# Two mixture-of-experts stages: norm taken in by halves, three tiles of gate and up before the combine weights

### What does this kernel compute?

```python
def _L1_ffn_ref(h, gate_w, gu_w, dp_w, sh_gate_w, sh_up_w, sh_down_w, sh_gate1_w):
    x = h.reshape(Bb * Tt, Hh)
    logits = x @ gate_w.T
    topv, topi = jax.lax.top_k(logits, TOP_K)
    rw = jax.nn.softmax(topv.astype(jnp.float32), axis=-1).astype(x.dtype)
    W = jnp.zeros((N, E), x.dtype).at[jnp.arange(N)[:, None], topi].set(rw)
    gu = jnp.einsum('nh,eih->nei', x, gu_w)
    gate, up = (gu[..., :I], gu[..., I:])
    inter = jax.nn.silu(gate) * up
    inter_w = inter * W[:, :, None]
    out = jnp.einsum('nei,ehi->nh', inter_w, dp_w)
    sh_inter = jax.nn.silu(x @ sh_gate_w.T) * (x @ sh_up_w.T)
    out = out + jax.nn.sigmoid(x @ sh_gate1_w.T) * (sh_inter @ sh_down_w.T)
```

### Which lines change?

`layernorm` is no longer called for the two stages. `experts` does the norm itself, tokens 0 to 511 first, and the transposes, high and low parts and router products of that half run while the other half is normed; there is no barrier between norm and experts. Gate and up of rounds 0 to 5 (tiles 0 to 2) run before the combine weights are known: silu goes to `hp[r]`, VectorE multiplies it by up between the operations of the choice (`ahead`). When `cT` is there, TensorE spreads the rows of tiles 0 and 1 into the freed banks, tile 2's come through memory, and VectorE multiplies `hp[r]` by them; the down products of rounds 0 to 4 follow in a row. Tiles from 3 on run as before. At the end block 0 is transposed and added before the last down product of block 1, and the output is stored in four pieces instead of eight.

```diff
@@ TensorE
+                turned(0)
+                pe.wait_ge(s_rs, 1)
+                route(0, acc[0][0])
+                turned(1)
+                pe.wait_ge(s_wlo, 1)
+                gate_or_up(psG[0], 0, 0, tokens(0), s_g)
+                route(1, acc[0][1])
+                logits_back(0, acc[1][0])
+                gate_or_up(psU[0], 0, 1, tokens(0), s_u)
+                logits_back(1, acc[1][1])
+                for r in range(1, 2 * AHEAD):
+                    if r % 2 == 0:
+                        pe.wait_ge(s_wlo, r // 2 + 1)
+                    if r >= 2:
+                        pe.wait_ge(s_t, r - 1)
+                    gate_or_up(psG[r % 2], r // 2, 0, tokens(r % 2), s_g)
+                    gate_or_up(psU[r % 2], r // 2, 1, tokens(r % 2), s_u)
+                for half in range(2):
+                    combine_turned(half)
+                combine_spread(0, 0)
+                combine_spread(0, 1)
+                combine_spread(1, 0)
+                pe.wait_ge(s_le, 2)
+                drop(0)
+                combine_spread(1, 1)
+                for q in range(1, 2 * AHEAD - 1):
+                    drop(q)
...
+                def combine_spread(j, half):
+                    pe.wait_ge(s_sel, 1)
+                    pe.wait_ge(s_cte, half + 1)
+                    pe.wait_ge(s_t, 2 * AHEAD - 1 + half)
+                    pe.matmul((psG, psU)[j][half][:, :], sel[0:ROWS, j, :], cT[0:ROWS, tokens(half)],
+                              start=True, stop=True).then_inc(s_b0, 1)
...
+                def drop(q):
+                    down(q + 1, q // 2, q % 2, q < 2, False)
...
+                results(0)
                 down(2 * NT, LAST % 3, 1, False, True)
...
+                results(1)
@@ ScalarE
+                def silu(r):
+                    act.wait_ge(s_g, r + 1)
+                    act.activation(hp[r][:, :], psG[r % 2][:, :], ACT.Silu).then_inc(s_a, 1)
...
+                spread(0)
+                high(0)
+                spread(1)
+                split_hi(0, 0, 0)
                 act.wait_ge(s_z, 1)
...
+                logits_out(0)
+                high(1)
                 split_hi(1, 1, 0)
+                logits_out(1)
+                for half in range(2):
+                    logits_in(half)
+                silu(0)
+                silu(1)
                 act.wait_ge(s_e, 1)
-                act.activation(ex[:, :, :], ex[:, :, :], ACT.Exp).then_inc(s_e, 1)
+                last = act.activation(ex[:, :, :], ex[:, :, :], ACT.Exp)
...
+                split_hi(2, 2, 0)
+                for r in range(2, 2 * AHEAD):
+                    silu(r)
...
+                for r in range(2 * AHEAD):
+                    high_product(r // 2, r % 2)
+                    if r == 3:
+                        split_hi(3, 0, 1)
+                split_hi(4, 1, 1)
@@ VectorE
+                def ahead(r):
+                    dve.wait_ge(s_u, r + 1)
+                    dve.wait_ge(s_a, r + 1)
+                    dve.tensor_tensor(hp[r][:, :], hp[r][:, :], psU[r % 2][:, :], ALU.mult).then_inc(s_t, 1)
+
+                variances(0)
                 dve.wait_ge(s_r, 16)
                 link(dve.tensor_copy(rhi[:, :, :], rw[:, :, :]))
                 dve.tensor_tensor(rlo[:, :, :], rw[:, :, :], rhi[:, :, :].bitcast(F32), ALU.subtract).then_inc(s_rs, 1)
+                normalise(0)
+                variances(1)
+                low(0)
+                normalise(1)
+                low(1)
...
                 dve.tensor_tensor(ex[:, :, :], logits, wide(m8[:, :, 0:1]), ALU.subtract).then_inc(s_e, 1)
-
+                ahead(0)
                 dve.tensor_tensor(gt[:, :, :], logits, wide(kth), ALU.is_gt)
                 link(dve.tensor_tensor(eq[:, :, :], logits, wide(kth), ALU.is_equal))
+                ahead(1)
...
+                ahead(2)
...
+                ahead(3)
...
+                ahead(4)
+                last = dve.tensor_tensor(cmb[:, :, 0:E], ex[:, :, :], rsum[:, :].unsqueeze(2).broadcast_to([P, TILES, E]),
+                                         ALU.mult)
...
                 last.then_inc(s_c, 1)
+                ahead(5)
+                dve.wait_ge(s_t, 2 * AHEAD)
+                for r in range(2 * AHEAD):
+                    j, blk = r // 2, r % 2
+                    if j < 2:
+                        dve.wait_ge(s_b0, r + 1)
+                        share_of = (psG, psU)[j][blk][:, :]
+                    else:
+                        dve.wait_ge(s_cw[0], 32)
+                        share_of = cw[0][:, tokens(blk)]
+                    if r >= 2:
+                        dve.wait_ge(s_hlo, r - 1)
+                    dve.tensor_tensor(h[blk][:, :], hp[r][:, :], share_of, ALU.mult).then_inc(s_h, 1)
```

More of the change, by code:

```diff
@@ L1135, in _, with experts @@
                             dve.tensor_tensor(pbT[:, :], psT[0][:, 0:P], blockmask[:, :], ALU.mult).then_inc(s_ae, 1)
-def experts(nc, sems, name, X, xhi, xlo, ident, stream, router, cdram, E, K, NT, gated, out=None, s_out=None):
+def experts(nc, sems, name, X, ident, stream, router, cdram, E, K, NT, gated, out=None, s_out=None):
     with ExitStack() as ctx:
@@ L1165, in segments @@
             return [(p0 - j * P, p1 - j * P, min(p0 // share, E)) for p0, p1 in zip(cut, cut[1:])]
+        xn = sb("xn", [P, TILES, HID])
+        stats, mv = sb("stats", [P, TILES, 6]), sb("mv", [P, TILES, 2])
+        var, sd, r0, t0, rstd = (sb(n, [P, TILES]) for n in ("var", "sd", "root", "newton", "rstd"))
+        xhi, xlo = sb("xhi", [P, HC, TOK], F32R), sb("xlo", [P, HC, TOK], F32R)
         Wraw = [sb(f"Wraw{i}", [P, SW]) for i in range(3)]
@@ L1181, in experts @@
         h = [sb(f"h{i}", [P, BLK]) for i in range(2)]
+        hp = [sb(f"hp{i}", [P, BLK]) for i in range(2 * AHEAD)]
         hhi = [sb(f"hhi{i}", [P, BLK], F32R) for i in range(2)]
@@ L1193, in experts @@
                              "a", "t", "h", "hhi", "hlo", "d", "y", "ye", "yv", "tr", "x"))
-        s_lt, s_lte, s_b0 = sem("lt"), sem("lte"), sem("b0")
+        s_lt, s_lte, s_b0, s_ee, s_sel = (sem(n) for n in ("lt", "lte", "b0", "ee", "sel"))
+        s_var, s_sd, s_xn, s_xt, s_xhi, s_xlo = (sem(n) for n in ("var", "sd", "xn", "xt", "xhi", "xlo"))
         LAST = NT - 1
+        H = TILES // 2
+        tokens = lambda half: slice(half * BLK, half * BLK + BLK)
         TURNS = (NT - 5) // 6 * 2
         def tiles(eng, body):
-            for j in range(3):
-                body(j, j % 3, j % 2, j // 3)
             with eng.Fori(0, TURNS // 2) as i:
@@ L1224, in weights @@
                                      ).then_inc(s_cw[j % 2], 16)
-                for j in range(3):
+                for j in range(4):
                     load(j)
@@ L1231, in _ @@
                 sp.wait_ge(s_cs, 32)
-                weights(1)
-                for j in range(3, NT):
+                weights(2)
+                for j in range(4, NT):
                     load(j)
@@ L1238, in _ @@
                     view = out.rearrange("(t p) h -> p t h", p=P)
[L1239 to L1242, removed]
+                    for n in range(4):
+                        sp.wait_ge(s_x, n + 1)
+                        sp.dma_start(view[:, 2 * n:2 * n + 2, :], X[:, 2 * n:2 * n + 2, :]).then_inc(s_out, 16)
+                    sp.wait_ge(s_out, 64)
             @block.gpsimd
@@ L1248, in _ @@
                 pool.memset(cmb[:, :, :], 0.0).then_inc(s_z, 1)
+                for j in range(2):
+                    for p0, p1, e in segments(j):
+                        last = pool.tensor_copy(sel[0:ROWS, j, p0:p1], ident[0:ROWS, e:e + 1].broadcast_to([ROWS, p1 - p0]))
+                last.then_inc(s_sel, 1)
                 pool.wait_ge(s_z, 3)
@@ L1265, in tile @@
                                            ALU.subtract).then_inc(s_hlo, 1)
-                        if blk == 1 and not (isinstance(j, int) and j >= LAST - 1):
+                        if blk == 1 and not (isinstance(j, int) and (j < AHEAD - 2 or j >= LAST - 1)):
                             split_lo(j + 2, (slot + 2) % 3)
-                split_lo(0, 0)
-                split_lo(1, 1)
+                for j in range(AHEAD):
+                    split_lo(j, j)
+                for j in range(AHEAD):
+                    tile(j, j, j % 2, 0)
                 tiles(pool, tile)
@@ L1273, in _, with turned, route @@
             def _(pe):
-                pe.wait_ge(s_rs, 1)
-                for blk in range(2):
-                    tok = slice(blk * BLK, blk * BLK + BLK)
+                def turned(half):
+                    for c in range(HC):
+                        for T in range(H * half, H * half + H):
+                            if c == 0:
+                                pe.wait_ge(s_xn, T + 1)
+                            last = pe.transpose(acc[c][half][:, (T % H) * P:(T % H + 1) * P], xn[:, T, c * P:(c + 1) * P],
+                                                ident[:, :])
+                        last.then_inc(s_xt, 1)
```

(132 more changed lines are left out.)

43 lines of the change are left out of this document (13 added, 30 removed).

### What did one profiled run look like?

The page is one execution under the profiler, slowest core; times in us unless marked ns, Lnnn a source line. Parts: engine busy times, 40 slices in busy tenths (PEclk is TensorE's granted clock), DMA queues, the critical chain, the costliest instruction groups (busy, mean ns, idle before and its releaser), DMA issues. The chain is left out here.

```text
span 1548.8 us, 21250 instructions
## 1 busy us (share of the span) xinstructions
PE 1335.0 (86%) x7128; PEld 985.7 (64%) x7128; DVE 915.1 (59%) x1676; ACT 701.7 (45%) x1318; POOL 917.5 (59%) x620
## 2 busy tenths in 40 slices
PE   6699999999999999886748999976836479999998
PEld 5477777776777776563336888852422348888886
DVE  4777777776777777327964333356768943333333
ACT  1477776676777676301223333323326133333332
POOL 2199999999999999906214555527301025555553
PEclk8799999999999999987969999988977669999999
DMA  8000000000000000000003334310000023443441
GB/s 261 11 10 14 12 12 12 12 12 13 12 12 12 11 12 1 0 14 14 1 32 97 107 107 119 109 38 0 1 28 0 0 79 106 116 116 101 114 119 55
DMA packets 48991, 73.67 MB, mean 48 GB/s; under 512 B 29629, under 2 KB 31933, under 8 KB 48481
## 3 DMA queue, kind: packets, MB, share of 16 engines
q1 hardware_dynamic: 48896, 72.47, 16.5%
HBM read 71.07 MB, written 1.38 MB: 47 GB/s over the span
## 5 line engine op out<-in xcount | busy, mean ns | idle before, releaser
L712 DVE TENSOR_REDUCE la_nm<-la_psS 128x1 f32<-128x400 f32 (+1 forms) x512 | 287.7, 573 | 73.5 <-PE la_psS L466 48.6
L543 POOL TENSOR_TENSOR la_PS<-la_PS,la_PT 128x1024 f32<-128x1024 f32 x128 | 302.8, 2366 | 14.5 <-POOL la_PS L543 0.5
L651 ACT ACTIVATE la_PT<-la_psE 128x512 f32<-128x512 f32 x384 | 228.0, 599 | 169.7 <-PE la_psE L490 154.3
L1264 POOL TENSOR_TENSOR f_hlo<-f_h,f_hhi 128x512 fp32r<-128x512 f32 x116 | 149.7, 1290 | 249.0 <-ACT f_hhi L1412 249.0
L1468 DVE TENSOR_TENSOR f_t<-f_psU,f_cw 128x512 f32<-128x512 f32 x116 | 80.2, 691 | 299.2 <-PE f_psU L1296 299.1
L466 PE MATMUL la_psS<-la_KThi,la_Q 128*128 128x400 f32 (+1 forms) x512 | 177.8, 370 | 22.7 <-DVE la_Q L703 20.9
L1412 ACT ACTIVATE f_hhi<-f_h 128x512 fp32r<-128x512 f32 x116 | 73.3, 632 | 273.3 <-DVE f_h L1473 273.3
L502 PE MATMUL la_psV<-la_PT,KV 128*64 128x256 f32 x1536 | 184.5, 383 | 0.0
L489 PE MATMUL la_psE<-la_Q,la_KThi 128*128 128x512 f32 (+1 forms) x416 | 168.3, 405 | 2.0 <-issue 2.0
L490 PE MATMUL la_psE<-la_Qm,la_KTlo 128*128 128x512 f32 (+1 forms) x416 | 165.1, 397 | 0.0
L502 PEld LDWEIGHTS la_psV<-la_PT,KV 128*64 128x64 f32 x1536 | 105.0, 137 | 62.4 <-issue 16.1
(11 more groups left out here) (310 smaller groups left out, 2580.1 us busy)
## 6 DMA issues: line engine op xcount, KB each, us to landing
f_cw<-f_combine SPq DMA_DIRECT2D x88, 256.0 KB, 3.9
f_Wraw<-in_f_stream SPq DMA_DIRECT2D x58, 384.0 KB, 4.5
raw<-in_ctx SPq DMA_DIRECT2D x16, 384.0 KB
lw_wq<-in_wq SPq DMA_DIRECT2D x1, 2048.0 KB, 18.2
lw_wo<-in_woT SPq DMA_DIRECT2D x1, 2048.0 KB, 21.9
f_cw<-f_combine SPq DMA_DIRECT2D x4, 448.0 KB, 3.6
lw_wkcq<-in_wkcqT SPq DMA_DIRECT2D x1, 1536.0 KB, 13.0
f_cw<-f_combine SPq DMA_DIRECT2D x4, 384.0 KB, 3.8
```

Of the source, the lines that this page charges most:

```text
L543: pool.tensor_tensor(s[:, 1:3, :], s[:, 1:3, :] if n else t[:, 0:2, :], t[:, 2 + 2 * n:4 + 2 * n, :], ALU.add).then_inc(s_add, 1)
L651: act.activation(weights_of(qt, kt), psE[kt % 3][0:rows(kt), :], ACT.Exp).then_inc(s_ex, 1)
L712: dve.tensor_reduce(nm[:, k, c:c + 1], psS[c % 2][:, 0:min(b, KEYS) - a], AX.X, ALU.max).then_inc(s_mx, 1)
L1264: pool.tensor_tensor(hlo[blk][:, :], h[blk][:, :], hhi[blk][:, :].bitcast(F32), ALU.subtract).then_inc(s_hlo, 1)
```

### How long did it take before?

| | before |
|---|---|
| time, median of 3 runs | 1547.86 us (1547.0 to 1549.3) |
| the profiled execution's own time | 1550.56 us |
| its span in the trace | 1548.8 us |
| granted TensorE clock, mean | 0.93 |
| busy: TensorE, VectorE, GpSimd, ScalarE | 86%, 59%, 59%, 45% of the span |
| `f0`: first operation of its norm | 794.67 us from the span's start |
| `f0`: logits on the chip, choice begins | 814.06 us |
| `f1`: first operation of its norm | 1228.42 us |
| `f1`: logits on the chip, choice begins | 1249.82 us |
| `f1`: first matmul of the logits, first gate matmul | 1242.63 us, 1252.46 us |
| VectorE: one 128x512 product (`f_t`), mean | 0.691 us |
| GpSimd: split of a product (`f_hlo`), of a tile's weights (`f_Wlo`), means | 1.290 us, 1.856 us |
| last down product ends (start of the copies out) | 1541.51 us |

### Faster or slower?

Run time went down by 1.1%.

| | before | after |
|---|---|---|
| time, median of 4 runs | 1547.67 us (1547.0 to 1549.3) | 1529.84 us (1528.35 to 1532.07) |
| ratio, 95% interval | | 0.9888 (0.9875 to 0.9901) |
| the profiled execution's own time, its span | 1550.56 us, 1548.8 us | 1532.07 us, 1530.4 us |
| `f0`, from its norm to the next block's | 240.1 us | 240.5 us |
| `f1`, from its norm to the end | 320.4 us | 306.5 us |

The kernel is 17.8 us faster. Read by stage (the lower rows, from the first operation of one norm to that of the next), the two profiled executions differ by 13.9 us in `f1`, by nothing in `f0`, and by 5.1 us in the three blocks of the last row, which the change does not touch.

The account below looks back on a forecast made before the run. TensorE was taken to set the end, with gains only in lead-ins and tail: 10.5 us in the second stage, about 4 in the first, 2 and 1 in the tails, together 17, giving 1531 us, range 1521 to 1542.

Parts of the forecast that it names:

- the large term: Second expert stage's lead-in: gate and up work done during the choice of experts saves 10.5 us.
- Second stage: Lead-in of the second expert stage: 102 matmuls done near 1279, as if started at 1255.6, saving 10.5 us.
- First stage: Lead-in of the first expert stage: 60 matmuls ahead (13.7 us) set the pace, logits some 2 us later, about 4 us saved.
- Tail: Ends of both stages: four larger stores, half early, save 2 us, and the first stage's tail 1.
- The way to slower: Both lead-ins: at 0.59 clock, 60 early matmuls take 9.5 us more per stage, logits 2 us later; 1554 us; slower 0.11.

### Why was the prediction right?

**The main cause: in the second expert stage, TensorE now multiplies gate and up of three tiles while VectorE chooses the experts.** With the change in that stage alone the kernel was 13.2 us faster (1533.71 against 1546.88 us). With all of it kept but those 60 matmuls held until the choice was over, it was no faster at all (1547.70 us), and TensorE stood 12.8 us waiting for the choice; some 2.9 us of that loss are the lower clock that the wait left behind it, the rest, about 11, the overlap. The norm in halves alone gave 2.5 us, the work ahead behind the old norm 5.4. The overlap needs the earlier start, which brings the first gate matmul from 24.0 to 12.8 us into the stage; the 72 matmuls then end with the choice, 0.1 us apart (1257.35 against 1257.43 in the trace).

The prediction said 1531 us and the time is 1529.84. It was right for the large term and right in the sum by some luck. It added 10.5 us in the second stage, 4 in the first and 3 in the tails to 17. In the two traces the changed stages are only 13.5 us shorter (13.7 by the medians of the two stages changed one at a time); the rest of the 17.8 us lies outside what the prediction counted:

- **Second stage, 10.5 us forecast of the lead-in, 13.0 in the trace.** (The lead-in is the time from a stage's norm to its steady rounds, less what the matmuls of the rounds done by then take at the steady pace of 0.229 us: 37.8 us before, 24.8 after.) The prediction had the logits come back no sooner, the choice take 13.4 us plus 3.5 for the products in it, and 12 us from there to tile 3. The logits came 2.6 us sooner (18.8 us into the stage against 21.4), and the choice took 14.7 us in all; against that, the way to tile 3 took 14.6. Two operations of the choice, which stood beside GpSimd's weight split before, were shorter without it. The timeline before shows VectorE beside that split, and then the same two operations after, with a later split at the end:

```profile
1250.60 4.05 POOL L1257 TENSOR_TENSOR f_Wlo<-f_Wraw,f_Whi 128x768 fp32r<-128x768 f32 x2 [8.67 <-ACT f_Whi L1379]
1250.97 1.99 DVE L1433 TENSOR_TENSOR f_ex<-f_L,f_m 128x512 f32<-128x512 f32 x1
...
1252.88 2.31 DVE L1435 TENSOR_TENSOR f_gt<-f_L,f_m 128x512 f32<-128x512 f32 x1
```

```profile
1242.74 1.11 DVE L1563 MAX8 f_m<-f_L 128x8 f32<-128x64 f32 x8 [4.38 <-ACT f_L L1447]
...
1243.88 0.69 DVE L1565 TENSOR_TENSOR f_ex<-f_L,f_m 128x512 f32<-128x512 f32 x1
...
1245.33 0.68 DVE L1567 TENSOR_TENSOR f_gt<-f_L,f_m 128x512 f32<-128x512 f32 x1
...
1247.97 2.74 POOL L1269 TENSOR_TENSOR f_Wlo<-f_Wraw,f_Whi 128x768 fp32r<-128x768 f32 x1 [7.69 <-ACT f_Whi L1426]
...
1249.10 1.63 DVE L1573 TENSOR_SCALAR f_need<-f_need 128x8 f32<-128x8 f32 x1
```

The subtraction took 1.99 us beside the split and 0.69 without, the comparison 2.31 and 0.68. The Trainium skill, "SBUF — State Buffer", section "SBUF: two separate sides", says that of a VectorE operation with two inputs in SBUF and a GpSimd operation that reads SBUF, the one that starts first has the port they share for the whole instruction and the other waits; the trace agrees, with 1.3 and 1.6 us lost here. Time was lost beside a split after the change too: a small operation of the choice, `f_need`, took 1.63 us instead of 0.17 beside a later split, and the 14.6 us to tile 3 hold round 4's product on VectorE, 2.25 us instead of 0.69 beside a split, behind which TensorE waited 1.81 us.

- **First stage, 4 us forecast of the lead-in, 1.0 in the trace, and 1.6 lost again in the round behind it.** This is the step that failed: the seam from the work ahead to tile 3, that is transposes and weighting and five down products, was put at 12 us, and its clock was left out. (With 12 us the prediction's own numbers give 5.2 us saved; it said about 4.) The work ahead went as forecast or better: it was over 33.8 us into the stage, against 35 by the prediction's numbers (logits at 816 us, then 13.7). But the seam took 17.6 us, from 825.80 to 843.39: 2.6 us more than forecast as in the second stage, which took 14.6, from 1257.49 to 1272.06, for the same instructions, and 3.0 on top:

```profile
825.80 1.03 PE L1321 MATMUL f_acc<-ident,f_cmb 128*128 128x128 f32 x8
...
829.86 0.50 PE L1353 MATMUL f_acc<-f_hhi,f_Whi 128*128 128x512 f32 x1
...
842.82 0.73 PE L1357 MATMUL f_acc<-f_hlo,f_Whi 128*128 128x512 f32 x2 [1.83 <-POOL f_hlo L1276]
...
843.39 0.40 PE L1336 MATMUL f_psG<-f_xhi,f_Whi 128*128 128x512 f32 x1
```

By 4 us stretches, the granted clock (third number from the end) of the second stage's seam (first four rows) and of the first stage's (last four, 840 to 844 left out):

```profile
1257.50:1261.50 4.00, 3.71 (x14) 1.91 (x14) 1.89 (x3) 1.71 (x3) 0.00 (x0) 1.00 0.23 67
1261.50:1265.50 4.00, 3.88 (x15) 2.52 (x15) 1.44 (x3) 1.26 (x2) 3.64 (x3) 1.00 0.69 185
1265.50:1269.50 4.00, 4.00 (x18) 2.88 (x16) 2.13 (x2) 2.00 (x3) 3.03 (x3) 1.00 0.99 273
1269.50:1273.50 4.00, 2.19 (x10) 1.66 (x10) 0.81 (x1) 1.36 (x2) 4.00 (x4) 1.00 0.49 120
828.00:832.00 4.00, 4.00 (x11) 1.89 (x9) 2.07 (x3) 1.26 (x2) 2.25 (x2) 0.80 0.07 20
832.00:836.00 4.00, 4.00 (x7) 1.95 (x7) 0.94 (x2) 0.63 (x1) 1.53 (x2) 0.50 0.82 252
836.00:840.00 4.00, 4.00 (x16) 3.10 (x16) 1.05 (x2) 2.00 (x3) 2.00 (x2) 0.84 0.81 207
844.00:848.00 4.00, 4.00 (x13) 3.10 (x12) 0.07 (x1) 0.58 (x1) 1.80 (x2) 0.57 0.50 161
```

In the second stage the clock stood at 1.00, the level of 2.4 GHz, all through; in the first it fell to 0.50, 1.2 GHz, after TensorE had run out of gate and up work at 825.8 and had only transposes and spread matmuls with waits between, and again after the 1.83 us wait of the fifth down product. By this comparison the clock cost 3.0 us in the seam and 1.6 in the round behind it (5.7 us instead of 4.1); without the 3.0 the lead-in would have saved the 4 us forecast, by estimate. In the trace with the change in the first stage alone the clock fell in the same place and the seam took 18.5 us, but the round behind it ran at 1.00; that kernel was 0.5 us faster by the medians (1546.37 against 1546.88 us), 1.9 by the ratio. Three more traces of the second stage's seam show 14.6 to 14.8 us at 1.00. Why the same instructions kept the clock in one stage and not in the other was not found (one difference in the traces, untested, is that the spread matmuls read 17 rows of weights in the first stage and 65 in the second), and 18 matmuls without use put into the seam's gaps brought the time nothing (1546.85 against 1547.28 us): in the profiled execution the clock then stayed at 1.00, but they held up the down products, and the seam took 17.4 us. So the clock as the cause is read from traces and not shown by a run that changed it alone.

- **Tail, 3 us forecast, about 1 measured.** What is left of the stages behind the lead-ins is 0.9 us shorter in the second and under 0.2 in the first, by the stage lengths less the lead-ins (and, in the first, less the slow round). The prediction counted the stores and not that block 0's transposes now stand ahead of the last down product. That product used to start 0.77 us after the one before it had ended, and now starts 2.1 us after; first the timeline before, then after:

```profile
1537.98 0.62 PE L1338 MATMUL f_acc<-f_hlo,f_Whi 128*128 128x512 f32 x2
...
1539.37 0.50 PE L1334 MATMUL f_acc<-f_hhi,f_Whi 128*128 128x512 f32 x1 [0.77 <-ACT f_hhi L1412]
```

```profile
1520.41 0.62 PE L1357 MATMUL f_acc<-f_hlo,f_Whi 128*128 128x512 f32 x2
...
1523.13 0.47 PE L1353 MATMUL f_acc<-f_hhi,f_Whi 128*128 128x512 f32 x1
...
1523.69 4.30 SPq L1249 DMA_DIRECT2D out<-X  x4
...
1526.92 0.68 DVE L1622 TENSOR_TENSOR X<-X,f_psU 128x512 f32<-128x512 f32 x1
```

- **Blocks that the change does not touch, 5.1 us in the two profiled executions, not forecast.** They are no part of the change as far as the runs show. The block ahead of the first stage is the same in all kernels run and took either 97.6 to 97.7 us (the whole change, and the one with idle matmuls in the first stage) or 100.5 to 100.6 us (the other six traces, the kernel before among them). The two lengths go with the clock: over the block's first 50 us it was granted 0.83 in the two short traces and 0.73 in the six long ones, and the first 16 matmuls of its projections took 7.1 us with the whole change and 9.1 with the second stage changed alone. What set the clock was not found. As for the rest, the two blocks between the stages took 189.3 to 191.6 us in all six experiments, whichever stage was changed, against 193.7 before and 191.4 after. The kernel before ran from 1545.1 to 1550.1 us on one chip. The medians of the two stages taken alone make 13.7 us, the whole change 17.8; by their intervals (some 3.6 us, 2 us and 2 us either way) the two agree, and the remaining 4 us are not assigned.

- **The way to slower, a clock of 0.59 through the work ahead, did not come about.** The lead-in of the second stage was granted 0.89 against 0.66 before, and the 60 matmuls ran at full clock in both stages.

### What carries over to other kernels?

Where the engine that bounds a kernel waits for a chain of small operations on another, look for work of its own that needs only a linear factor from that chain, and apply the factor afterwards; the gain can be no more than the shorter of the wait and the work (here 12.8 and 13.7 us), so move the operands' loads and splits early enough that this work starts with the chain and not behind it. Test the overlap by holding the moved work back with one wait: here that took back all of the gain, where going back to the old norm took back 7.8 of 13.2 us; but look at the clock behind the wait, which was 2.9 us of it. And give a lead-in with gaps a range for both levels of the clock, since the same seam cost 14.6 us at one level and 17.6 to 18.5 partly at the other.

### What was not expected of the hardware?

The same sequence of instructions was granted different clocks in two stages of one execution: 0.50 over 4 us in one, 1.00 throughout in the other. A VectorE operation on 128 x 8 elements with one input (`f_need`, 0.17 us before) took 1.63 us beside a GpSimd weight split. And with nothing changed in it, the block ahead of the first stage took either 97.6 to 97.7 us or 100.5 to 100.6 in eight traces, with nothing between, at a granted clock of 0.83 or 0.73 over its first 50 us: so the difference of two profiled executions can hold 3 us that no change made.
